# A decoder layer on eight cores: first weights in four loads, context work inside the first two head groups, the mask as a product, probabilities turned by 64-blocks

## The chip, the cores and the metric

The program runs on all 8 cores of one Trainium2 chip. Each core takes 128 of 1024 tokens (2 of 16 sequences of 64) and does the whole layer for them; the cores don't exchange data. The time is device microseconds of the slowest core, lower is better. A core has TensorE (PE, matrix products into PSUM), VectorE (DVE), ScalarE (ACT), GpSimd (POOL), and SyncE (SP), which here only issues transfers.

## The reference, cut to what matters

```python
x = layernorm(x)                                  # (16, 64, 512)
q, k, v = x @ w_q, x @ w_k, x @ w_v               # 32 query heads, 8 key/value heads, 128 wide
lk, lv = (x @ w_lq) @ w_lk, x @ w_lv              # latent keys and values, 32 heads
q, k, lk = rope(q), rope(k), rope(lk)
attn = causal_softmax(q, repeat(k, 4)) @ repeat(v, 4)
lat  = causal_softmax(q, lk) @ lv
x = x0 + attn @ w_o + lat @ w_lo
# cross attention over the context (8 heads of 64; softmax of keys over the sequence)
context = softmax(Wk ctx) (Wv ctx)^T;  out = context^T softmax(Wq xn);  out = Wo out + bo, normalised
# feed-forward: int4-quantised weights w_gate, w_up (1376 x 512), w_down, fp8-quantised activations
```

## The kernel before

Attention runs in KVH = 8 groups: one key/value head, four query heads, four latent heads. Per group and in this order TensorE computes the projections of the next group (q into PSUM bank PJ0, k and v into PJ1, latent values into PJ0, latent keys into PJ1), VectorE applies the rotary factors (`rope`, L784 to L805), POOL adds the two rotary parts (`add_rope`, L525), TensorE turns the heads (`turn_heads`, L1223) into the two banks TB and one quarter of S. VectorE copies the turned keys (`keys`, L807) and ScalarE the turned queries (`queries`, L663). TensorE computes the scores of both token halves into S (L1323). VectorE adds the mask, finds the row maximum and subtracts it (L896 to L900); ScalarE exponentiates (L702); VectorE sums, inverts and multiplies into `probs` (L913), a block-diagonal 128x128 tile per head whose zeros POOL wrote once. TensorE turns `probs` (L1339), ScalarE copies it to `pT`, TensorE multiplies by the values (L1349), ScalarE copies the result to `aT`. The output products (L1238) of a group run in the next one; those of group 7, and half of group 6, behind the last.

Feed-forward weights are prepared meanwhile. 68 "uses" (`SCHEDULE`, L135) are spread over the groups' places. A use is a turn (four transposes into one of two PSUM banks UB; VectorE reduction, scale, reciprocal and product; ScalarE rounding in two passes; POOL product; for rows a store to `scratch`) or a turn back (transposes, a ScalarE copy `hi`, a VectorE difference `lo`). TensorE may fill a bank when VectorE has finished with it two uses earlier (L1144 to L1149). `PLACES` and `PER_PLACE` (L172) say how many uses stand at which place of a group: one at each of 8 places, 12 in the last group. Each engine walks its own hand-written order and waits for semaphores.

Ahead of group 0 stands the context stage: U = Wv Wo, eight context key tiles (L1265), each with a VectorE maximum and a ScalarE exponential; the turned exponentials (L1278), four context sums (L1287) into S, and their product with U (L1316), which VectorE scales into `MT`. The projections of group 0 are interleaved with it; its scores wait until all of it is done.

SP issues the transfers in order (L446 to L486): constants, x, context, w_lq, three context weights, the projection weights of groups 0 and 1 (2560 KB and 256 KB each, two buffers), three of the output weights (1 MB) after POOL's first gathers and, for the third, the context sums, then by `lk_full` and `o_done`. POOL gathers w_gate and w_up (8 gathers of 128 rows of 1376 floats) once group 0's weights have landed, and the ring of w_down rows after the context sums.

## Time and profile before

| | us |
|---|---|
| median of 3 runs | 375.93 (374.88 to 384.45) |
| span of the profiled execution, slowest core | 363.8 |
| median of the runs less this span | 12.1 |
| TensorE busy | 303.0 |
| start of the scores of groups 0, 1, 2 | 49.7, 81.9, 110.3 |
| end of the last output product | 282.1 |

The span is that of one execution from its first to its last instruction. A product of fp32 operands has two records, a transpose and a bf16 product one.

### The profile page before, as it was taken

To read this page: it belongs to the slowest core of one execution; us is meant where nothing else is said; L and a number is where in the kernel's file an instruction comes from. 1 tells how busy PE (TensorE), PEld (TensorE's weight loads), DVE (VectorE), ACT (ScalarE), POOL (GpSimd) and SP (SyncE) were. 2 spreads that over 40 slices of the span, in tenths; PEclk is the share of its full clock that TensorE was granted. 3 is DMA by queue.
4 is the path that set the end of the run, shared out by engine and by line. 5 is a ranking of instruction groups with operands and counts; after the bars stand their busy time and mean duration, and the time that the engine had idled before them with its cause. 6 is when DMAs were issued, how large, how long until landed. Compare 5 with 4: busy or idle time off the path is not lost. (4 is left out here: it accounts for less than half of the span.)

```text
span 363.8 us, 4298 instructions; the slowest of 8 cores (357.7 to 363.8 us)
## 1 busy us (share of the span) xinstructions
PE 303.0 (83%) x1468; PEld 179.7 (49%) x1468; DVE 230.0 (63%) x512; ACT 130.6 (36%) x278; POOL 124.4 (34%) x129
## 2 busy tenths in 40 slices
PE   1977973959989979969979998989299779969974
PEld 1534452635655655645646655655274236635431
DVE  2224427697788797867577957453545784675882
ACT  1514300372454363444244163332253495003110
POOL 2054171242435442454233165236220158120230
PEclk9989998787999999998998999999789999989999
DMA  7999999575159859379629648516610100000001
GB/s 191 321 330 327 326 348 325 189 209 195 48 182 271 302 182 309 140 238 291 251 82 316 238 106 318 197 31 213 249 53 0 29 2 0 2 0 0 2 1 38
DMA packets 13358, 62.32 MB, mean 171 GB/s; under 512 B 1840, under 2 KB 2368, under 8 KB 10256
## 3 DMA queue, kind: packets, MB, share of 16 engines
q1 hardware_dynamic: 6448, 42.22, 35.6%
q0 software_dynamic: 3776, 14.11, 12.1%
q10 hardware_dynamic: 3104, 5.64, 4.1%
q8 instruction: 13, 0.21, 0.2%
q14 instruction: 17, 0.14, 0.2%
HBM read 56.06 MB, written 5.90 MB: 170 GB/s over the span
## 5 line engine op out<-in xcount | busy, mean ns | idle before, releaser
L1196 PE MATMUL PJ<-qkv_room,xT 128*128 128x512 f32 (+1 forms) x192 | 78.2, 552 | 2.7 <-ACT ring L680 2.7
L1238 PE MATMUL O<-wo,early 128*128 128x512 f32 x128 | 61.7, 609 | 0.0
L541 POOL TENSOR_TENSOR unit<-unit,u_scale 128x512 f32<-128x512 f32 (+2 forms) x34 | 36.2, 1066 | 58.4 <-ACT unit L642 58.2
L1196 PEld LDWEIGHTS PJ<-qkv_room,xT 128*128 128x128 f32 x192 | 36.3, 200 | 33.4 <-issue 28.0
L533 POOL TENSOR_TENSOR roped<-rope 128x512 f32<-128x512 f32 (+1 forms) x24 | 23.9, 997 | 68.0 <-DVE rope L801 67.8
L640 ACT ACTIVATE unit<-unit 128x512 f32<-128x512 f32 (+2 forms) x34 | 20.8, 613 | 43.1 <-DVE unit L833 43.0
L1238 PEld LDWEIGHTS O<-wo,early 128*128 128x128 f32 x128 | 22.6, 195 | 17.3 <-issue 17.3
L839 DVE TENSOR_TENSOR w_room<-UB,w_room 128x512 f16<-128x512 f32 (+1 forms) x22 | 14.8, 678 | 24.0 <-ACT w_room L621 23.9
L827 DVE TENSOR_REDUCE u_rec<-UB 128x32 f32<-128x512 f32 (+2 forms) x34 | 22.6, 665 | 6.5 <-PE UB L1165 4.1
L496 POOL DMA_INDIRECT ring<-scratch,bits x22 | 21.9, 994 | 13.7 <-PE UB L1179 7.8
L621 ACT ACTIVATE early<-TB 128x512 f32<-128x512 f32 x32 | 17.3, 592 | 20.6 <-PE TB L1339 13.1
L833 DVE TENSOR_TENSOR unit<-UB,u_rec 128x512 f32<-128x512 f32 (+2 forms) x34 | 22.8, 671 | 1.2
L839 DVE TENSOR_TENSOR wd_room<-UB,wd_room 128x512 f16<-128x512 f32 (+2 forms) x16 | 8.0, 521 | 24.5 <-ACT wd_room L621 24.5
L642 ACT ACTIVATE unit<-unit 128x512 f32<-128x512 f32 (+2 forms) x34 | 20.9, 615 | 1.1
L798 DVE TENSOR_TENSOR rope<-PJ,const 128x512 f32<-128x512 f32 (+1 forms) x24 | 13.2, 550 | 9.2 <-PE PJ L1196 7.9
L1339 PE MATMUL TB<-const,probs 128*128 128x128 f32 x64 | 9.8, 304 | 10.7 <-DVE probs L913 10.7
L621 ACT ACTIVATE vals<-PJ 128x128 f32<-128x128 f32 (+1 forms) x16 | 6.9, 432 | 32.6 <-PE PJ L1196 32.6
L588 POOL TENSOR_TENSOR qkv_room<-qkv_room,vals 128x512 f32<-128x512 f32 x7 | 7.3, 1042 | 29.1 <-DVE vals L970 29.1
L1156 PEld LDWEIGHTS UB<-const,w_room 128*128 128x128 f32 (+1 forms) x88 | 11.4, 149 | 10.5 <-issue 6.5
L1349 PE MATMUL TB<-early,vals 128*128 128x128 f32 x128 | 16.5, 285 | 0.0
L1179 PEld LDWEIGHTS UB<-const,ring 128*128 128x128 f32 (+1 forms) x88 | 11.1, 148 | 10.8 <-issue 5.8
L913 DVE TENSOR_TENSOR probs<-s_sb,bits 64x512 f32<-64x512 f32 x16 | 15.7, 980 | 0.4
(230 smaller groups left out, 534.1 us busy)
## 6 DMA issues: line engine op xcount, KB each, us to landing
qkv_room<-w_qkv SPq DMA_DIRECT2D x8, 2560.0 KB
wo<-w_o SPq DMA_DIRECT2D x16, 1024.0 KB
scratch<-unit ACTq DMA_DIRECT2D x20, 256.0 KB, 7.3
wlk<-w_lk SPq DMA_DIRECT2D x8, 256.0 KB
scratch<-unit ACTq DMA_DIRECT2D x2, 192.0 KB, 8.2
ring<-scratch,bits POOLq DMA_INDIRECT x22, 6.7
const<-constants SPq DMA_DIRECT2D x1, 266.5 KB, 2.8
X_sb<-x SPq DMA_DIRECT2D x1, 256.0 KB, 3.9
```

Source lines behind the costliest of these rows:

```text
L496: return pool.indirect_dma_start(out=out, out_offset=None, in_=table, in_offset=bass.IndirectOffsetOnAxis(ap=idx, axis=0))
L533: nc.gpsimd.tensor_tensor(M.roped[:, lo:lo + w], M.rope1[:, src], M.rope2[:, src], ALU.add).then_inc(s["roped"], 1)
L541: nc.gpsimd.tensor_tensor(unit, unit, spread(M.u_scale[0:n, u % UNIT_SLOTS, 0:w // BLK], w // BLK), ALU.mult)\
L621: return nc.scalar.activation(dst, src, ACT.Copy, scale=scale)
L640: nc.scalar.activation(unit, unit, ACT.Copy, scale=WS, bias=ROUND).then_inc(s["raised"], 1)
L642: nc.scalar.activation(unit, unit, ACT.Copy, bias=-ROUND).then_inc(s["rounded"], 1)
L827: own.link(V.tensor_reduce(rec, bank, AX.X, ALU.max, apply_absolute_value=True))
L833: V.tensor_tensor(blocks(unit_of(M, u)[0:n, 0:w]), bank, spread(rec, nb), ALU.mult)\
L839: ins = V.tensor_tensor(lo, bank, hi, ALU.subtract)
L1196: ins = T.matmul(out, lhs[:, k, :], rhs[:, k, :], start=(k == 0), stop=(k == KT - 1))
L1238: ins = T.matmul(M.O[:, :], M.aT[:, g % 2, kind * GROUP + h, :], M.wo[:, q % WO_SLOTS, h, :], start=(q + h == 0), stop=(q == 2 * KVH - 1 a ...
L1349: ins = T.matmul(M.TB[:, kind * GROUP + h, :], M.vals[:, g % 2, lo:lo + HD], M.pT[:, 2 * h + kind, :], start=True, stop=True)
```

## The change

- Group 0's weights arrive in four transfers (queries 1 MB, keys and values, latent keys, latent values), each with its semaphore, ahead of the context and its weights. Group g > 0 still has one.
- Context key tiles, exponentials, sums and product are written between the steps of groups 0 and 1. These two groups have no place for uses but 3 to 6 of group 1 (six uses); groups 2 to 6 have ten at seven places, in the order 2, 2, 1, 1, 2, 1, 1; the last has 12.
- Latent keys are projected before latent values, so POOL's sums of the next group come before place 2.
- The mask is a bf16 product of an identity with the mask into S, on which the score products accumulate; VectorE reads the scores from PSUM for the maximum and the subtraction.
- Probabilities stay in one 128x512 tile. Each 64x64 block is turned by a product with a 64x64 identity (16 products instead of 8 transposes). The weighted values are ten products over 64 rows.
- ScalarE copies the turned keys, before the queries. The maxima of row scales are taken at the end from all kept scales, not as a running maximum.
- POOL's gathers of w_gate wait for group 1's weights and stand behind group 0's rotary sums, those of w_up behind group 1's, the ring behind the turned exponentials. The first three output weights wait for nothing.
- Buffers move so that this is free of overlap (context tiles in the w_down room, exponentials in `unit`).

The core of the diff; what is left out is buffers and the same order on ScalarE and VectorE:

```diff
-PLACES = 8
-PER_PLACE = [1] * (PLACES * (KVH - 1)) + [1, 1, 2, 2, 2, 2, 1, 1]
+PLACES = 7
+PER_PLACE = [0] * PLACES + [0, 0, 0, 2, 2, 1, 1] + [2, 2, 1, 1, 2, 1, 1] * (KVH - 3) + [1, 1, 2, 2, 2, 2, 2]
...
+            c = GROUP * HD
+            for name, cols in (("first_q", slice(0, c)), ("first_kv", slice(c, c + 2 * HD)), ("first_lk", None),
+                               ("first_lv", slice(c + 2 * HD, QKV))):
+                if cols is None:
+                    sp.dma_start(M.wlk[:, 0], D["w_lk"][0]).then_inc(s[name], 16)
+                else:
+                    sp.dma_start(M.wqkv[:, 0, :, cols], D["w_qkv"][0][:, :, cols]).then_inc(s[name], 16)
+
...
+            pool.wait_ge(w_ld[1], 32)
+            gather_rows(0)
             for g in range(KVH):
+                ahead = g + 1 < KVH
+                if ahead:
+                    add_rope(g + 1, 0)
+                for place in (0, 1):
+                    for v in uses_at(g, place):
+                        at_use(v)
+                if ahead:
+                    add_rope(g + 1, 1)
+                    add_rope(g + 1, 2)
+                if g == 0:
+                    gather_rows(1)
+                    pool.wait_ge(s["eT_full"], KT)
+                    for q in range(RING):
+                        fill_ring(q)
+                for place in range(2, PLACES):
                     for v in uses_at(g, place):
                         at_use(v)
 
@@ -657,67 +683,91 @@
                 act.wait_ge(s["lv_full"] if kind else s["kv_full"], g + 1)
...
 
             def queries(g):
                 act.wait_ge(s["T_full"], g + 1)
+                copy(M.keys[:, 0, :], M.S[:, 0:P])
+                copy(M.keys[:, 1:, :], TB1).then_inc(s["kT_rdy"], 1)
                 copy(M.qT[:, :, :], TB0).then_inc(s["qT_rdy"], 1)
+
...
+            def shift_scores(g):
+                dve.wait_ge(s["S_full"], g + 1)
+                own.link(V.tensor_reduce(M.rmax[:, 0, :], Ssc, AX.X, ALU.max))
+                V.tensor_tensor(M.s_sb[:, :, :], Ssc, M.rmax[:, 0, :].unsqueeze(2).to_broadcast([P, HK, SEQ]),
+                                ALU.subtract).then_inc(s["shifted"], 1)
+
+            def normalise(g):
+                dve.wait_ge(s["exp_done"], g + 1)
+                own.link(V.tensor_reduce(M.rmax[:, 1, :], M.s_sb[:, :, :], AX.X, ALU.add))
+                own.link(V.reciprocal(M.rmax[:, 1, :], M.rmax[:, 1, :]))
+                V.tensor_tensor(M.s_sb[:, :, :], M.s_sb[:, :, :], M.rmax[:, 1, :].unsqueeze(2).to_broadcast([P, HK, SEQ]),
+                                ALU.mult).then_inc(s["p_rdy"], 1)
+
...
+            def scores(g):
+                pe.wait_ge(s["qT_rdy"], g + 1)
+                pe.wait_ge(s["kT_rdy"], g + 1)
+                if g == 0:
+                    pe.wait_ge(s["bits16"], 2)
+                T.matmul(Ssc, M.ident16[:, :], M.mask16[:, :].unsqueeze(1).to_broadcast([P, HK, SEQ]), start=True, stop=False)
+                for h in range(GROUP):
+                    for b in range(NB):
+                        ins = T.matmul(Ssc[half(b), h:HK:GROUP, :], M.qT[:, h, half(b)], M.keys[:, 0:h + 2:h + 1, half(b)],
+                                       start=False, stop=(h == GROUP - 1))
+                ins.then_inc(s["S_full"], 1)
+
+            def turn_probabilities(g):
+                pe.wait_ge(s["p_rdy"], g + 1)
+                for a in range(HK):
+                    for b in range(NB):
+                        ins = T.matmul(M.TBh[half(b), 0, a, :], M.s_sb[half(b), a, :], ident[half(b), half(b)],
+                                       start=True, stop=True)
+                ins.then_inc(s["PT_full"], 1)
+
+            def weighted_values(g):
+                pe.wait_ge(s["pT_rdy"], g + 1)
+                pe.wait_ge(s["v_rdy"], 2 * g + 2)
+                for h in range(1 + GROUP):
+                    rows = slice(0, GROUP) if h == 0 else slice(GROUP + h - 1, GROUP + h)
+                    for b in range(NB):
+                        ins = T.matmul(M.TBh[:, b, rows, :], M.vals[half(b), g % 2, h * HD:(h + 1) * HD],
+                                       M.pT[half(b), rows, :], start=True, stop=True)
+                ins.then_inc(s["AV_full"], 1)
...
+            pe.wait_ge(s["cT_rdy"], 1)
+            context_keys(0)
+            context_keys(1)
+            turn_heads(0)
+            pe.wait_ge(s["U_rdy"], 1)
+            scores(0)
+            context_keys(2)
+            projection(1, 0)
+            for n in (3, 4):
                 context_keys(n)
+            projection(1, 1)
+            turn_probabilities(0)
+            projection(1, 2)
+            context_keys(5)
+            weighted_values(0)
+            for n in (6, 7):
                 context_keys(n)
+            projection(1, 3)
             turn_exponentials(0)
+            turn_heads(1)
+            context_sums(0)
             turn_exponentials(1)
+            scores(1)
+            projection(2, 0)
+            context_sums(1)
             turn_exponentials(2)
+            projection(2, 1)
+            turn_probabilities(1)
+            context_sums(2)
             turn_exponentials(3)
+            projection(2, 2)
             context_sums(3)
+            weighted_values(1)
+            projection(2, 3)
+            context_product()
+            out_projection(0, 0)
+            uses(1, 3)
+            uses(1, 4)
+            turn_heads(2)
+            out_projection(0, 1)
+            for g in range(2, KVH):
                 ahead = g + 1 < KVH
+                scores(g)
                 if ahead:
                     projection(g + 1, 0)
                 uses(g, 0)
+                out_projection(g - 1, 0)
                 uses(g, 1)
                 if ahead:
                     projection(g + 1, 1)
+                else:
+                    out_projection(g - 1, 1)
+                turn_probabilities(g)
                 if ahead:
                     projection(g + 1, 2)
                 uses(g, 2)
+                if ahead:
+                    out_projection(g - 1, 1, range(GROUP // 2))
+                weighted_values(g)
                 if not ahead:
                     break
                 uses(g, 3)
                 projection(g + 1, 3)
                 uses(g, 4)
+                turn_heads(g + 1)
+                out_projection(g - 1, 1, range(GROUP // 2, GROUP))
                 uses(g, 5)
                 uses(g, 6)
 
             uses_left = [v for place in range(3, PLACES) for v in uses_at(KVH - 1, place)]
+            heads = [(KVH - 1, kind, h) for kind in range(2) for h in range(GROUP)]
             for i, (step, kind, h) in enumerate(heads):
+                for v in uses_left[2 * i:2 * i + 2]:
                     use(v)
                 if i == len(heads) - 3:
                     turn_columns(1)
```

## Rows read from the trace of the kernel before

**Rows 1.** The page: span and cores; busy time by engine.
```profile
span 363.8 us, 4298 instructions; the slowest of 8 cores (357.7 to 363.8 us)
...
PE 303.0 (83%) x1468; PEld 179.7 (49%) x1468; DVE 230.0 (63%) x512; ACT 130.6 (36%) x278; POOL 124.4 (34%) x129
```

**Rows 2.** Busy time by stretch: us, each engine (records), granted clock, DMA share, GB/s.
```profile
0.00:110.29 110.29, 83.74 (x393) 50.13 (x394) 60.71 (x136) 38.55 (x73) 38.62 (x47) 0.92 0.78 250
110.29:249.10 138.81, 127.36 (x608) 79.17 (x608) 99.04 (x215) 56.40 (x109) 56.41 (x57) 0.98 0.64 212
222.82:249.10 26.28, 24.98 (x125) 15.64 (x124) 13.69 (x28) 9.02 (x20) 10.27 (x11) 1.00 0.42 136
249.10:282.10 33.00, 26.15 (x125) 16.48 (x126) 15.14 (x32) 11.15 (x19) 6.86 (x7) 0.90 0.40 138
282.10:363.80 81.70, 65.70 (x345) 33.94 (x342) 55.14 (x130) 24.48 (x79) 22.51 (x20) 0.97 0.03 8
```

**Rows 3.** TensorE's waits, whole span; last row 82 to 250: total, times, longest.
```profile
PE S L1228 <- POOL roped L533: 13.8, 7, 3.5
PE TB L1339 <- DVE probs L913: 10.7, 3, 5.9
...
PE S L1228 <- POOL roped L533: 11.8, 6, 3.5
```

**Rows 4.** TensorE in order of time: start, us to the last end, records (x).
```profile
20.27 5.37 PE L1196 MATMUL PJ<-qkv_room,xT 128*128 128x512 f32 x8 [2.71 <-ACT ring L680]
...
62.88 1.97 PE L1339 MATMUL TB<-const,probs 128*128 128x128 f32 x8 [5.89 <-DVE probs L913]
...
114.85 0.60 PE L1156 MATMUL UB<-const,w_room 128*128 128x128 f32 x4
115.29 3.60 PE L1238 MATMUL O<-wo,early 128*128 128x512 f32 x8
...
121.21 1.09 PE L1339 MATMUL TB<-const,probs 128*128 128x128 f32 x8 [0.15 <-DVE probs L913]
122.14 3.60 PE L1196 MATMUL PJ<-qkv_room,xT 128*128 128x512 f32 x8
```

**Rows 5.** Busy time by stretch: of TensorE alone, then of all engines.
```profile
64.60:70.10 5.50, 5.50 (x11) 0.64 0.71 252
...
50.00:60.00 10.00, 6.99 (x38) 4.30 (x34) 3.10 (x6) 0.80 (x2) 3.78 (x4) 1.00 1.01 345
```

**Rows 6.** TensorE in order of time: forms near those of the change.
```profile
8.06 1.09 PE L1138 MATMUL TB<-const,s_sb 128*128 128x128 f32 x4 [8.06 <-DVE s_sb L781]
...
11.91 1.98 PE L1257 MATMUL UB<-early 64*64 64x64 f32 x32
...
45.57 1.16 PE L1316 MATMUL UB<-early 64*128 64x128 f32 x16 [0.70 <-ACT early L621]
...
281.95 3.21 PE L1131 MATMUL TB<-idle 128*128 128x512 bf16 x14
```

**Rows 7.** VectorE, 82 to 250 us, by form: busy us, mean ns.
```profile
L833 DVE TENSOR_TENSOR unit<-UB,u_rec 128x512 f32<-128x512 f32 x22 | 15.2, 691 | 0.8
...
L913 DVE TENSOR_TENSOR probs<-s_sb,bits 64x512 f32<-64x512 f32 x12 | 12.6, 1050 | 0.3
...
L832 DVE RECIPROCAL u_rec<-u_scale 128x32 f32<-128x32 f32 x22 | 7.8, 353 | 0.8
```

**Rows 8.** ScalarE by form, 0 to 52, then 82 to 250 us.
```profile
L680 ACT ACTIVATE ring<-O,bits 128x512 f32<-128x512 f32 x3 | 2.1, 687 | 10.3 <-DVE bits L853 8.8 <-issue 1.5
...
L640 ACT ACTIVATE unit<-unit 128x512 f32<-128x512 f32 x22 | 13.8, 629 | 28.9 <-DVE unit L833 28.9
...
L621 ACT ACTIVATE qT<-TB 128x512 f32<-128x512 f32 x6 | 3.5, 591 | 6.5 <-PE TB L1230 6.5
```

**Rows 9.** POOL by time; DMA issues by line, median us to landing.
```profile
21.05 1.03 POOL L496 DMA_INDIRECT w_room<-w_gate,bits  x1 [13.42 <-DMA wlk<-w_lk]
...
ring<-w_downT,bits POOLq DMA_INDIRECT x11, 18.0
```

## What the change will do to the time

> **What bounds the kernel now.** I read the head of the page first: the spans of the eight cores differ by 6 us and the slowest sets the time [rows 1]. The profiled execution's span is 363.8 us; the median of the runs is 375.93, so about 12.1 us lie around the span. I keep these 12.1 and forecast the change of the span. Next, on the same page, the busy times: TensorE 303 of 363.8 us, VectorE 230, ScalarE 131. So the question is where TensorE's 61 idle us lie and what its half-speed stretches cost. The busy time by stage answers it [rows 2]. Until the scores of group 2 (110.29) TensorE is idle 26.6 us; in groups 2 to 6 it is idle 11.5 us in 138.8; the last group and the output products take 33.0, of which 6.9 idle; the rest, 81.7 us of cross attention and feed-forward, isn't touched.
>
> The waits by line name the idle time [rows 3]: 13.8 us before the heads are turned (POOL's rotary sum comes late) and 10.7 before the probabilities are turned, 5.9 of it in group 0 and most of the rest in group 7; the first product starts at 8.06 [rows 6]. Idle time has a second price. After 5.9 idle us the probabilities' turn took 1.97 us against 1.09 in group 2 [rows 4], and over 64.6 to 70.1 us the granted clock was 0.64 of full, so mostly the lower of its two levels, 1.2 and 2.4 GHz [rows 5]. The first query product, after a wait of 2.7, took 5.37 against 3.60 for the same form in group 2 [rows 4]. Adding such excesses over group 2's durations along the timeline (six runs of products before 110.29) I estimate 7.7 us up to there, about 3 in groups 2 to 6 and 2.2 in the last stage.
>
> **The front (before the scores of group 2).** The 83.7 busy us less 7.7 of slow clock are 76.0 us of work. What leaves it: before, 16 weight uses were done by then (eight places in each of two groups), now six. A use is four transposes, 0.44 us from start to start (114.85 to 115.29) [rows 4]; ten are 4.4 us. Weighted values: before 16 records of 128 columns; at the spacing of the transposes' double (two records for one, 0.93 us for 8 transposes) that is about 1.8 us a group. Now they are products over 64 rows in two halves. The nearest row is the context product, also 64*128 in two halves: 16 records of 128 columns in 1.16 us, about 68 ns from start to start [rows 6]. The same 2048 record-columns at that rate are 1.1 us; with some as long runs of 256 I take 1.0, so -0.8 a group. Bounds: 0.9 to 1.8. The mask product is one bf16 record of 512 columns: fourteen such took 3.21 us, so +0.23 [rows 6]. The turned probabilities become 32 records of 64x64 instead of 8 transposes (0.93 us a group, 121.21 to 122.14) [rows 4]. The nearest row is the U product, 32 records 64x64 in 1.98 us. It ran while four transposes took 1.09 us [rows 6] instead of 0.60 [rows 4], so at about half rate; at full rate it is 1.0. I take 0.95, no change, and keep 2.0 as the upper bound: +1 us a group. ScalarE then copies one block of 512 columns instead of two (0.59 less), which nobody waits for: TensorE has a latent key product, a use and half an output product in between, 3.0 us, against 0.8 for turn and copy.
>
> Here a page speaks against the change. The Trainium skill, TensorEngine Tiling (Array Packing), Restrictions, says that column tiling excludes TensorE's transpose mode for fp32 and that two row tiles can't use one PSUM bank at the same time. The new turn writes both halves to one bank, so by that page it would go half after half. The sum would then be 1 us a group higher, which is the upper bound above; no row here has this diagonal form.
>
> So the front's work is 76.0 - 4.4 - 2x0.8 + 2x0.23 = 70.5 us after the first 8.1 idle: 78.6. Now the stalls, from a schedule by hand with the durations of [rows 4, 7, 8]. The first weights: today group 0's weights are one transfer of 2560 KB, and POOL, which waits for this group's loads, goes on at 21.05 [rows 9]. In the change constants, x, w_lq and the 1 MB of queries come first, 1.8 MB; at the 345 GB/s moved over 50 to 60 us [rows 5] that takes 5.3 us from an issue near 2, so they land near 9. The bound on the other side is 20, as now, if the transfers share the engines evenly. TensorE is ready at about 12, so the product starts there instead of 20.27. U, context keys 0 and 1 and the turned heads end near 28. Scores 0 wait for ScalarE, which has two context exponentials (0.69 each, and some 0.2 to read the sum) and three copies (0.59, 0.59 and some 0.3 for the 128 columns) to do: 2.8 us. In group 1 the third copy of exponentials stands before the normalisation in VectorE's order: 0.8. The four uses in places 3 and 4 come back to back with two PSUM banks; each first-of-pair wait is a turn on VectorE (reduction and product over 512 columns, 0.69 each, reciprocal 0.35, scale some 0.2: 1.93 us), together 3.2. The copies before scores 2 wait for the last of these: 1.2. With small waits of 2 that is 10 us of stalls, and I add 2.5 us of slow clock (7.7 for 18.5 idle us before, less in proportion and for shorter waits). Scores 2 start at 78.6 + 12.5 = 91 instead of 110.3: **-19 us**. All the context work lies inside this sum; what covers its waits is the projection of groups 1 and 2 between its steps. On SP's queue the third weight load (2.8 MB) is issued after group 0's last product, near 25, and three output weights (3 MB) no longer wait for the gathers and the context sums but follow it at once. On POOL's queue eight weight gathers of about 1.2 us each stood ahead of its first rotary sum [rows 9]; now four (2.8 MB) follow group 0's sums and four those of group 1. So 8.6 MB are queued near 25, 25 us at 345 GB/s, to about 50, and the load for group 2 is needed near 54: it just fits, and costs nothing while that holds. POOL's eight gathers into the ring come after the last turned exponentials (65 us in the schedule); use 2 needs the first four, issued by 70 and, at the 18.0 us of median landing [rows 9], there by 88, where TensorE wants it at 79. I take the landing as shorter, because the median was measured while the DMA engines were fully used (share 1.01 [rows 5]); the 9 us are a bound.
>
> **Groups 2 to 6.** Work a group: 25.0 us (group 6, 24.98 busy [rows 2]) + 2 more uses 0.87 + 0.23 - 0.8 = 25.3. POOL's sum comes earlier in the group, so the 11.8 us before the turned heads in this stage go [rows 3]. What is late next: two uses in a place with two PSUM banks. In group 3 the order is turn, back, turn, down-turn ... TensorE reaches the fourth at +8.2 us, but its bank belongs to the back, whose ScalarE copy stands behind the rounding of the turn (two passes of 0.63 [rows 8]), whose ratio waits for shift, normalise and rope on VectorE: free at +10.3, a stall of 2.1. In place 4 a pair is turned just before the heads, and ScalarE has to finish these units before it copies the keys (now its own, 0.9, off VectorE) and the queries (0.59). Group 4, from the end of its scores: TensorE turns the pair (a back, then a row turn) by +21.6 and the heads by +22.7; VectorE waits for ScalarE's copy of the back, ends it at 22.8 and the turn at 24.7; ScalarE rounds until 26.0 and copies until 27.5; TensorE has done half an output product and two uses by 25.3 and waits 2.3 for the queries. In the same way the scores wait 2.4, 1.2, 2.3, 2.0 and 0 us in groups 2 to 6 (group 6 has only backs), and the first kind adds 2.1 in group 3 and 1.0 in group 5: 11.0. So 5x25.3 + 11 + 2.5 of slow clock = 140 us against 138.8: **+1**. VectorE has less to do in the chain itself: the mask add (some 0.7), two multiplications of 64 rows (1.05 each) for one near 0.7, the two copies of keys (some 0.9), about 3.0 us a group against two more uses, 2.5 [rows 7].
>
> **Last group.** 33.0 us, less 6.9 idle, less 2.2 slow, are 24.0; with mask and values 23.4. Output products of group 6 now stand before the probabilities, cover for its wait of some 4.8 us (6.9 us of products); without that cover it is back. Pairs of backs need about 2.1 us against 1.74 of TensorE work, with the column maximum over 704 instead of 64 columns about 2 us of stalls in all: 25.5, **-7.5**.
>
> **Sum.** 363.8 - 19.3 + 1.2 - 7.5 = 338.2; with 12.1 around it 350 us.
>
> **The rivals.**
> - *The loop's waits vanish too* (backs and copies find their slots): 11 + 2.5 less, 337 us. For it: ScalarE and VectorE are idle much of the loop (busy 99 and 56 of 138.8 us [rows 2]). Against it: their order is fixed. 15%.
> - *The front gains only half*: the first piece lands near 20 or the load for group 2 or the ring's gathers come 8 to 9 us late, because transfers share the engines; or the 64-block turn costs 1 us a group. Either gives 8 to 10 us back: 359. For it, POOL's wait until 21.05. 18%.
> - *No change within 2%*: both of these and loop waits half again as long: 370. 10%.
> - *Slower*: the waits of place 4 in full. If VectorE enters it with a backlog, two turns and two roundings and the copies follow one another, 2x(1.93 + 1.26) + 1.5 = 7.9 us with TensorE idle, and each such wait lowers its clock (+1.5). Five groups of 25.3 + 7.9 + 1.5 are 173.5 against 138.8, +34.7; the sum is 350 + 33.5 = 383. It decides from 6.6 us of waits a group above my 2.7. Against it: VectorE is busy 20 us a group on average (99 in five [rows 2]) and loses as much as it gains. 5%.
>
> **How the numbers follow.** My forecast has 52%, its own range 342 to 357. The range reaches into the first two rivals: 336 to 364, with some 2 in 10 outside. Two per cent is 7.5 us, about what a measurement of this kernel tells from no change: faster (under 368.4) 52 + 15 + 18 = 85%, same 10, slower 5.
>
> **What would show it.** First query product near 12 us; scores 2 near 91; groups of 28 us with no wait before the turned heads but waits for ScalarE's query copy or u_lo; turned probabilities 0.95 us for 32 records (2.0 if half after half); values 1.0; the last scores to the end of the output products 25.5; the rest 81.7. A load or gather named as releaser on TensorE, or groups over 33 us, would prove me wrong.

## The result, and the profile after

| | before | after |
|---|---|---|
| median of the runs made together (lowest to highest), us | 380.19 (374.88 to 385.52) | 362.74 (362.62 to 366.11) |
| span of the profiled execution, slowest core | 363.8 | 361.0 |
| core 0 of that execution: up to the scores of group 2 | 107.6 | 96.6 |
| groups 2 to 6 | 138.7 | 153.1 |
| last group, to the last output product | 28.8 | 26.9 |
| rest | 82.9 | 82.6 |

The ratio after/before is 0.966, 95% interval 0.963 to 0.969: 3.4% faster, about 13 us against the shown median of 375.93. I had forecast 350, 26 us faster.

In many executions of either kernel some cores have a granted clock of about 0.81 over long stretches and take longer; in those where every core's mean clock was at least 0.925, the old kernel took 367.05 to 372.83 us (15 of the 32 executions in the sets of the experiments, median 369.45) and the changed one 362.62 to 366.11 (five, median 362.75). By these the gain is 1.8%; the 3.4% rests on old executions of 374.88 and 375.93 us, above all fifteen.

The busy times on the page stand against [rows 1]:

```profile
span 360.6 us, 4709 instructions; the slowest of 8 cores (355.8 to 361.0 us)
...
PE 308.0 (85%) x1700; PEld 175.2 (49%) x1700; DVE 206.7 (57%) x458; ACT 131.8 (37%) x286; POOL 123.8 (34%) x131
```

The busy time by stretch of the slowest core (5) answers to [rows 2]. The stretches are the front, groups 2 to 6, the last group and the rest; the columns are those of [rows 2].

```profile
0.00:97.17 97.17, 81.30 (x411) 45.13 (x412) 36.81 (x85) 29.23 (x59) 32.06 (x41) 0.89 0.93 294
97.17:252.09 154.92, 139.70 (x795) 83.75 (x792) 100.69 (x214) 67.33 (x130) 63.76 (x65) 0.94 0.57 189
252.09:278.40 26.31, 25.00 (x156) 13.94 (x153) 13.86 (x30) 10.82 (x19) 5.66 (x6) 1.00 0.48 146
278.40:361.00 82.60, 66.15 (x345) 33.78 (x343) 55.28 (x132) 24.51 (x79) 22.51 (x20) 0.98 0.03 8
```

The front is 13 us shorter (110.3 to 97.2) and the last group 6.7, but groups 2 to 6 took 154.9 us where they took 138.8: 16 us go back. In the waits of TensorE in groups 2 to 6 the rotary sum of [rows 3], 11.8 us, is gone; these stand in its place:

```profile
PE S L1344 <- ACT qT L647: 6.3, 4, 1.9
PE UB L1223 <- DVE unit L875: 1.9, 2, 1.1
PE UB L1207 <- DVE wd_room L881: 1.9, 1, 1.9
PE UB L1216 <- DVE wd_room L881: 1.7, 1, 1.7
PE UB L1216 <- DVE unit L875: 1.3, 1, 1.3
```

L1344 is the mask product, the first of the scores; it waits for ScalarE's copy of the turned queries. The others are uses waiting for a PSUM bank that VectorE hasn't read; with the smaller ones not shown they make 8.7 us. ScalarE in order of time shows why the copy is late at the end of group 2: two pairs of roundings (L666, L668) in a row, then the three copies.

```profile
123.09 0.63 ACT L666 ACTIVATE unit<-unit 128x512 f32<-128x512 f32 x1 [1.89 <-DVE unit L875]
123.75 0.63 ACT L668 ACTIVATE unit<-unit 128x512 f32<-128x512 f32 x1
...
125.02 0.63 ACT L666 ACTIVATE unit<-unit 128x512 f32<-128x512 f32 x1 [0.63 <-DVE unit L875]
125.68 0.63 ACT L668 ACTIVATE unit<-unit 128x512 f32<-128x512 f32 x1
126.21 0.26 ACT L647 ACTIVATE keys<-S 128x128 f32<-128x128 f32 x1
126.37 0.59 ACT L647 ACTIVATE keys<-TB 128x512 f32<-128x512 f32 x1
126.85 0.60 ACT L647 ACTIVATE qT<-TB 128x512 f32<-128x512 f32 x1
```

TensorE in order of time, the places that the forecast named; they answer to [rows 4] and [rows 6]:

```profile
11.47 7.55 PE L1247 MATMUL PJ<-qkv_room,xT 128*128 128x512 f32 x16 [0.60 <-DMA qkv_room<-w_qkv]
...
29.78 0.58 PE L1344 MATMUL S<-mask,ident 128*128 128x512 bf16 x1 [2.62 <-ACT qT L647]
30.29 1.98 PE L1347 MATMUL S<-keys,qT 128*64 128x128 f32 x16
32.20 2.07 PE L1308 MATMUL UB<-wd_room 64*128 64x512 f32 x2
34.20 6.40 PE L1247 MATMUL PJ<-qkv_room,xT 128*128 128x512 f32 x8
...
72.12 1.54 PE L1365 MATMUL TB<-pT,vals 64*128 64x256 f32 x20 [1.35 <-ACT pT L647]
73.59 5.40 PE L1247 MATMUL PJ<-qkv_room,xT 128*128 128x512 f32 x8
...
110.71 1.15 PE L1355 MATMUL TB<-const,s_sb 64*64 64x64 f32 x32
111.79 1.12 PE L1275 MATMUL PJ<-wlk,lqT 128*128 128x512 f32 x2
...
115.00 1.54 PE L1365 MATMUL TB<-pT,vals 64*128 64x256 f32 x20
116.47 0.66 PE L1207 MATMUL UB<-const,w_room 128*128 128x128 f32 x4
```

The first product starts at 11.5, as forecast. But after a wait of 2.6 us the projection at 34.20 took 6.40 us instead of 3.70, 1.7 times as long: mostly the lower level of the clock, longer than I had allowed.

### The profile page after: what moved, and what is told of

The parts are those of the page before. It is cut to its first block and busy times, and to the rows that moved or that the text cites. A ratio compares the mean times of both kernels' runs of the same rounds, so it can differ in the third digit from the quotient of the medians.

```text
span 360.6 us, 4709 instructions; the slowest of 8 cores (355.8 to 361.0 us)
## 1 busy us (share of the span) xinstructions
PE 308.0 (85%) x1700; PEld 175.2 (49%) x1700; DVE 206.7 (57%) x458; ACT 131.8 (37%) x286; POOL 123.8 (34%) x131
## 5 line engine op out<-in xcount | busy, mean ns | idle before, releaser
L1247 PE MATMUL PJ<-qkv_room,xT 128*128 128x512 f32 (+1 forms) x192 | 80.8, 568 | 1.4 <-DMA qkv_room<-w_qkv 1.4
L1299 PE MATMUL O<-wo,aT 128*128 128x512 f32 x128 | 60.2, 602 | 0.1
L666 ACT ACTIVATE unit<-unit 128x512 f32<-128x512 f32 (+2 forms) x34 | 20.9, 615 | 71.4 <-DVE unit L875 71.3
L556 POOL TENSOR_TENSOR unit<-unit,w_scale 128x512 f32<-128x512 f32 (+1 forms) x22 | 23.3, 1058 | 34.4 <-ACT unit L668 34.4
L1299 PEld LDWEIGHTS O<-wo,aT 128*128 128x128 f32 x128 | 22.8, 194 | 19.6 <-issue 19.1
L875 DVE TENSOR_TENSOR unit<-UB,u_rec 128x512 f32<-128x512 f32 (+2 forms) x34 | 22.8, 672 | 1.2
L668 ACT ACTIVATE unit<-unit 128x512 f32<-128x512 f32 (+2 forms) x34 | 20.9, 614 | 1.1
L1207 PE MATMUL UB<-const,w_room 128*128 128x128 f32 (+1 forms) x88 | 14.2, 285 | 6.1 <-DVE MT L909 2.2
L556 POOL TENSOR_TENSOR unit<-unit,u_scale 128x512 f32<-128x512 f32 (+1 forms) x12 | 11.6, 967 | 20.6 <-ACT unit L668 20.6
L509 POOL DMA_INDIRECT ring<-w_downT,bits x11 | 10.5, 956 | 18.2 <-PE UB L1319 15.5
L647 ACT ACTIVATE w_room<-UB 128x512 f16<-128x512 f32 (+1 forms) x22 | 12.4, 588 | 10.2 <-PE UB L1230 10.2
L647 ACT ACTIVATE wd_room<-UB 128x512 f16<-128x512 f32 (+3 forms) x22 | 10.4, 493 | 15.3 <-PE UB L1319 9.1
L1365 PEld LDWEIGHTS TB<-pT,vals 64*128 64x128 f32 x160 | 11.2, 187 | 7.6 <-ACT pT L647 5.6
```

Source lines behind the costliest of these rows:

```text
L509: return pool.indirect_dma_start(out=out, out_offset=None, in_=table, in_offset=bass.IndirectOffsetOnAxis(ap=idx, axis=0))
L556: nc.gpsimd.tensor_tensor(unit, unit, spread(scale_of(M, u), w // BLK), ALU.mult)\
L647: return nc.scalar.activation(dst, src, ACT.Copy, scale=scale)
L666: nc.scalar.activation(unit, unit, ACT.Copy, scale=WS, bias=ROUND).then_inc(s["raised"], 1)
L668: nc.scalar.activation(unit, unit, ACT.Copy, bias=-ROUND).then_inc(s["rounded"], 1)
L875: V.tensor_tensor(blocks(unit_of(M, u)[0:n, 0:w]), bank, spread(rec, nb), ALU.mult)\
```

## The experiments

Stages are medians over the cores of the profiled execution whose mean granted clock was at least 0.94, called undisturbed below; "a core" is the median span of all such cores in all runs of the kernel. The experiments come from four sets of runs; beside them the old kernel had 360.4, 360.7, 360.8 and 361.3 us by this measure, so it can be compared between sets.

| | front | groups 2 to 6 | last | a core | time, median (lowest) |
|---|---|---|---|---|---|
| before, two profiles | 107.7, 108.0 | 138.6, 138.8 | 30.7, 29.9 | 361.1 | 375.27 (371.64) |
| after, two profiles | 96.3, 95.4 | 153.9, 154.9 | 26.6, 26.6 | 358.1, 358.9 | 362.74 (362.62), 371.76 (363.69) |
| e4, eight uses | 95.0 | 137.1 | 45.4 | 359.1 | 381.95 (370.91) |
| e1, ScalarE order | none at 0.94 | none | none | 363.0 | 386.15 (371.06) |
| e5, loop waits filled | 95.0 | 155.8 | 26.6 | 360.1 | 365.70 (363.70) |
| e6, one load | 102.9 | 153.9 | 26.7 | 366.6 | 379.36 (371.39) |
| e8, whole blocks | 95.0 | 158.0 | 26.8 | 362.4 | 377.42 (369.50) |
| e7, mask by VectorE | none at 0.94 | none | none | 359.3 | 374.34 (370.93) |
| e9, spread, two sets | 95.0, 94.3 | 150.4, 151.0 | 26.4, 26.6 | 356.4, 353.2 | 370.89 (360.73), 367.76 (360.08) |
| e3, keys by VectorE | 95.2 | 151.0 | 26.6 | 356.2 | 370.07 (362.59) |
| e10, spread further | 95.2 | 152.9 | 27.1 | 358.5 | 381.28 (380.05) |
| e12, front filled | 91.0 | 155.0 | 26.9 | 355.9 | 368.64 (366.49) |
| e11, spread and keys | 93.2 | 151.1 | 26.4 | 355.2 | 368.14 (359.27) |
| e13, all three | 92.7 | 150.9 | 26.4 | 353.9 | 368.13 (367.63) |

**Both kernels again.** After, unedited:

> The changed kernel unedited, as the measure for the others of this call on the same chip. Both theories: the cores' spans at a granted clock near 0.96 are 356 to 361 us; the scores of group 2 start at 96 to 98 and the last output product ends near 278; the time is the slowest core's span plus 1.6 us.

Before, unedited:

> The kernel before, unedited, to see its stages on every core of another execution. If my reading of the result is right (most of what the profiled cores gained comes from the front, the time of the runs is the slowest core's span plus 1.6 us): its slowest core's span lies about 1.6 us under its time, the stage of groups 2 to 6 takes 138 to 140 us on cores at clock 0.94 or more, and scores 2 start at 105 to 111. Where the granted clock is lower on all of a core, I expect this kernel to lose more than the changed one, since it has fewer waits: over 15 us. The rival, that the 12.1 us I put around the span are real, wants time minus slowest span near 12.

The changed kernel ran beside the old one at 371.76 against 384.97 us. The ratio is again 0.966, but it confirms little: all seven old executions and three of the four changed ones had cores with a mean clock under 0.90. Its profiled execution: spans 355.6 to 362.2, the slowest just above what I expected; scores 2 at 89.6 to 98.7, where I expected 96 to 98. For the old kernel, time less the slowest core's span was 1.6 us (376.32 and 374.7), so nothing near 12 lies around the span. Its stages came out as expected but for one core with scores 2 at 115.9; on its two cores at clock 0.88 and 0.89 groups 2 to 6 took 146.5. These cores took 374.3 and 374.7 us, 13 more than the undisturbed 361.1, where I expected over 15.

**e4: eight uses a group in 2 to 6 instead of ten.**

```diff
-... + [2, 2, 1, 1, 2, 1, 1] * (KVH - 3) + [1, 1, 2, 2, 2, 2, 2]
+... + [1, 1, 1, 1, 2, 1, 1] * (KVH - 3) + [3, 3, 4, 3, 3, 3, 3]
```

> The changed kernel with eight uses in each of groups 2 to 6 (1, 1, 1, 1, 2, 1, 1) and 22 in the last group, none left out. Theory (waits): the pairs at places 0 and 1 cause the waits for a PSUM bank (1.3 to 1.9 us a group); groups shrink by 0.9 us of work and 2 to 3 of waits and slow clock, 15 us over five groups, while ten more backs in the last group cost 4.4 us of TensorE and up to 10 with waits for the two banks: 355 to 362. Rival (work): only the 0.9 us of work a group moves, 4.4 us in all, into a last group bound by the banks: 363 to 370.

Groups 2 to 6 fell from 154 to 137.1 us, 1.6 less than before the change. Ten uses cost 17 us there, 1.7 each, though TensorE needs 0.44 for one. The theory had 15 us. The ten went to the last stage, 26.6 to 45.4: 1.9 each, where it had at most 1.4, so the time of 370.91 missed it (355 to 362) and lies just above the rival's 363 to 370. On core 1, groups 2 to 6 with their waits:

```profile
96.10:234.90 138.80, 129.92 (x756) 77.42 (x753) 94.09 (x200) 60.65 (x118) 55.02 (x55) 0.98 0.55 195
```

```profile
PE S L1344 <- ACT qT L647: 7.2, 4, 1.8
PE UB L1207 <- DVE unit L875: 0.8, 2, 0.4
```

The wait for a bank is nearly gone, the wait for the query copy is not: its 7.2 us take back more than half of the 11.8 that the earlier rotary sum gave. I lay it to the ScalarE copies, of which e3 shows a part, and to the place of the last pair, which no run shows alone.

**e1: ScalarE copies keys and queries before the roundings of place 4.**

```diff
-                uses(g, 4)
                 if ahead:
                     queries(g + 1)
+                uses(g, 4)
```

> The changed kernel with one edit: on ScalarE the copies of the turned keys and queries stand ahead of the uses of place 4, not behind. Theory (waits): in groups 3 to 7 TensorE waits 0.7 to 1.9 us for the query copy, because ScalarE first rounds the units of place 4, and runs at about half rate for 2 to 4 us after that. The wait should go (8 us in all) and most of the slow stretch after it (about 7): 350 to 355 us against 362.7; if the wait only moves to the two uses of places 5 and 6, whose bank is then late, 358 to 361. Rival (work): the groups are longer because they hold ten uses and dearer products; then nothing of this comes back, 361 to 363.

A miss of my theory. In groups 2 to 6 no wait for the query copy is left, only these:

```profile
PE UB L1207 <- DVE unit L875: 2.6, 2, 1.4
PE UB L1216 <- DVE wd_room L881: 2.3, 2, 1.8
PE UB L1223 <- DVE unit L875: 2.1, 2, 1.3
```

and yet its undisturbed cores took 363.0 us, 4 to 5 more than the changed kernel. The profile was taken at a clock of 0.81, with groups 2 to 6 at 170.0; the changed kernel's same code at 0.82 (core 2 of e12) took 163.8, with 4.6 us of waits for the query copy. The roundings now stand behind ScalarE's wait for the turned heads. That this makes the chain of the pair end later is how I read it; shown is that taking this wait away alone doesn't shorten the stage.

**e3: VectorE copies the keys behind the pair.**

```diff
+                if ahead:
+                    dve.wait_ge(s["T_full"], g + 2)
+                    V.tensor_copy(M.keys[:, 0, :], M.S[:, 0:P])
+                    V.tensor_copy(M.keys[:, 1:, :], TB1).then_inc(s["kT_rdy"], 1)
```

> Undoes one part in groups 2 to 6: VectorE copies the turned keys behind the pair of uses in place 4, as before, and ScalarE only the queries. My theory (the pair of uses in place 4 is what makes the scores wait, through both engines in turn): the scores still wait, for VectorE's copy or ScalarE's, 1.5 to 3 us a group, and the stage of groups 2 to 6 stays at 153 to 158 us. The rival (the copies of the keys on ScalarE are what delays the query copy): the scores' waits shrink by the 0.9 us of those copies in each group, stage 148 to 151.

The rival's number came: 151.0, with the wait for the query copy at 3.9 us instead of 6.3. The copies on ScalarE, a part of the change, cost about 3 us in all. The wait doesn't vanish, as theory had it, but it is at most 1.3 us a time, where the theory had 1.5 to 3 and a stage of 153 to 158.

**e9: no two uses in a row in places 0, 1 and 4.** The four uses of places 0 and 1 are kept apart by half an output product or a projection, and one use of place 4 stands on either side of the turned heads. ScalarE's order is that of e1: keys and queries are copied ahead of both uses. Of the edit only the part on place 4 is shown.

```diff
-                uses(g, 4)
+                two = list(uses_at(g, 4))
+                use(two[0])
                 turn_heads(g + 1)
+                use(two[1])
```

> The changed kernel with its ten uses a group no longer in pairs on TensorE: one after the query projection, one between the halves of the output product, one behind it, one after the key and value projection, and the two of place 4 on either side of the turned heads; ScalarE copies keys and queries ahead of the uses of place 4. Work and uses are the same. Theory (waits of pairs for two PSUM banks and for ScalarE's order, and the slow clock after them, make the loop long): the 15 us of such waits in groups 2 to 6 fall below 5, and groups 2 to 6 take 136 to 142 us instead of 155: 345 to 352. Rival (VectorE's and ScalarE's work a group is too much for any order): the waits move to other uses, 357 to 362.

> The first spreading, unedited, for a direct comparison on one chip. Theory: stage of groups 2 to 6 149 to 151 us on cores at clock 0.94 or more, front as in the changed kernel, so a time 2 to 5 us under the changed kernel's 362.7. Rival: its single good cores were luck, 154 us as in the changed kernel.

Groups 2 to 6 took 150.4 and 151.0, 3 to 4 us less. The first theory, 136 to 142, failed, and the time of 360.73 lies in its rival's range (357 to 362); the second expectation, 149 to 151, held. The waits before the scores are gone and others have grown (core 0 of the second set):

```profile
94.40:244.30 149.90, 134.20 (x795) 80.52 (x792) 100.15 (x214) 67.19 (x130) 64.57 (x66) 0.99 0.57 197
```

```profile
PE UB L1207 <- DVE unit L875: 6.4, 4, 2.8
PE TB L1365 <- ACT pT L647: 3.0, 3, 2.1
```

This row also bounds the work: 134.2 us busy at a clock of 0.99, of which some 1.7 are slow rows in group 3, where I had put 5x25.3 = 126.5.

**e10: spread further**, one use of place 1 moved to place 2, its second one behind the weighted values, both of place 4 behind the turned heads.

> The ten uses of a group stand one at a time: one of place 1 goes to place 2, the second use of place 2 behind the weighted values, both of place 4 behind the turned heads with one head's output product between them. If what the loop lost is the back-to-back pairs (theory): groups of 27 to 29 us, stage of groups 2 to 6 138 to 146 us, about 5 to 10 us less than with the first spreading (149.9). If the loss is the sheer number of uses, ten, through the chain of VectorE and ScalarE of some 2 us a use (rival): 148 to 152, the waits only move.

152.9, just above the rival's 148 to 152 and far from the theory's 138 to 146. One group of it took 35.2 us, with a use waiting 3.7 us for a bank. None of the orders tried hides ten uses; that in this one they collide with the scores' own work on VectorE is how I read it.

**e5: the wait before the scores filled** with eight bf16 products that nothing reads.

```diff
                 uses(g, 6)
+                keep_busy(8, M.PJ[0][:, :])
```

> The changed kernel with eight bf16 products of 512 columns (1.8 us, results unused, into a PSUM bank free there) at the end of each of groups 2 to 6, ahead of the wait for the query copy. Theory (the idle time costs clock as well): the wait is filled, not removed; the granted clock stays full after it and the score and query products take 1.1 and 3.6 us again instead of 1.5 to 2.0 and 4.5 to 5.2: 5 to 8 us less, 355 to 358. Rival (the slow stretches come from the load of all cores, not from the wait): they stay, and the eight products add up to 3 us where the wait was shorter: 363 to 366.

The rival's number, 363.7 us, but not its reason: on all eight cores groups 4 and 5 now ran at full clock, in 29.5 and 29.9 us, where the changed kernel's cores had 29.8 to 32.2 at clocks of 0.91 to 1.00. So the waits do bring slow stretches. But groups 3 and 6 of core 0 took 34.2 and 31.8, where the changed kernel's had 32.8 to 33.6 and 28.5 to 30.0 (the rows are groups 3 to 6):

```profile
126.80:161.00 34.20, 29.95 (x168) 18.00 (x169) 24.41 (x50) 14.68 (x28) 12.82 (x13) 0.95 0.61 205
161.00:190.50 29.50, 27.90 (x166) 16.54 (x164) 20.41 (x45) 13.79 (x27) 15.04 (x15) 1.00 0.69 238
190.50:220.40 29.90, 28.14 (x165) 16.43 (x165) 19.24 (x44) 13.19 (x30) 12.50 (x13) 1.00 0.67 239
220.40:252.20 31.80, 29.47 (x167) 17.98 (x168) 14.90 (x30) 11.50 (x23) 13.13 (x14) 0.95 0.46 151
```

In group 6 the wait before the scores had become a wait of 2.3 us of a use for its bank, and the 40 products took TensorE some 9 us in the five groups (an estimate, at the 0.23 us of [rows 6]).

**e12: two waits of the front filled**: ten such products before the scores of group 0, six before the weighted values of group 1.

```diff
             pe.wait_ge(s["U_rdy"], 1)
+            pe.wait_ge(s["rope_in"], 3)
+            keep_busy(10, M.PJ[0][:, :])
             scores(0)
```

> The changed kernel with TensorE kept busy in two waits of the front: ten bf16 products of 512 columns into PJ0 ahead of the scores of group 0 (their wait was 2.6 us) and six into UB0 ahead of the weighted values of group 1 (1.4 us). Nothing reads them. Theory (the waits cause the half-speed stretches): from the scores of group 0 to those of group 1 21.8 us on every core, where the changed kernel's cores had 21.8 to 26.5, most 25.1; and 2 us less from there to the scores of group 2 (38.4 to 39.5 for 40.3 to 41.0), so scores 2 start at 90 to 93 and the time is 3 to 5 us under the changed kernel's. Rival (which stretches are slow is no matter of these waits): the spread of 21.8 to 26.5 stays, and the time with it.

The clearest result for the front. The same work from the scores of group 0 to those of group 1 took 21.8 to 26.6 us on the sixteen cores of the two profiles of the changed kernel, 21.8 on three of them; here, and in e13, it took 21.7 to 21.9 on all sixteen. (e11, without the filling, had 21.8 on five of its eight.) The time, 368.64 with a ratio of 1.001 (0.996 to 1.006) to the old kernel beside it, doesn't show the gain; the undisturbed core does, with 355.9 us for 358.1 and 358.9. Core 0:

```profile
25.75 2.34 PE L1182 MATMUL PJ<-idle 128*128 128x512 bf16 x10
28.48 0.39 PE L1344 MATMUL S<-mask,ident 128*128 128x512 bf16 x1 [0.40 <-ACT qT L647]
28.80 1.09 PE L1347 MATMUL S<-keys,qT 128*64 128x128 f32 x16
29.82 1.12 PE L1308 MATMUL UB<-wd_room 64*128 64x512 f32 x2
30.88 3.70 PE L1247 MATMUL PJ<-qkv_room,xT 128*128 128x512 f32 x8
...
67.57 3.70 PE L1247 MATMUL PJ<-qkv_room,xT 128*128 128x512 f32 x8
...
77.97 0.65 PE L1207 MATMUL UB<-const,w_room 128*128 128x128 f32 x4 [1.98 <-DVE MT L909]
```

The scores of group 2 start at 89.5 to 92.7, the 91 that I had forecast. The second filling gave little: 39.5 to 41.7 us from scores 1 to scores 2, median 39.8 for 40.4 and 41.0, where I expected 38.4 to 39.5. The projection at 67.57 takes 3.70 us, but the first use then waits 1.98 us for VectorE's `MT`. In the changed kernel either the one or the other was there: core 5 had 5.40 us for the projection and a wait of 0.23 (below), core 0 had 3.70 and a wait of 1.99. `MT` sets the time in both.

```profile
84.65 0.66 PE L1207 MATMUL UB<-const,w_room 128*128 128x128 f32 x4 [0.23 <-DVE MT L909]
```

**e11 and e13: the partial cures together.**

> The spreading of the four uses of places 0 and 1 and of the pair of place 4, with the keys of groups 3 to 7 copied by VectorE between the two uses of place 4. Theory (the two cures remove different waits: pairs into two banks, and ScalarE's queue): stage of groups 2 to 6 at 146 to 149 us, against 149.9 to 153 for the spreading alone and 151 for the keys alone. Rival (both remove the same wait before the scores): 150 to 153.

> All three together: spreading, keys by VectorE, filled waits in the front. Theory: front 90 to 93, stage of groups 2 to 6 as in the run with spreading and keys, spans of undisturbed cores 346 to 352, time near 356. Rival: front 90 to 98 as before the filling, time 360 to 363.

Spreading and the keys on VectorE don't add up: 151.1 us for groups 2 to 6, the rival. With ten uses in a group the stage holds at 151. The front filling adds its part (92.7); an undisturbed core of e13 took 353.9 us, above the 346 to 352 that I expected. In each execution of e13 some cores had a mean clock near 0.89, and its time stayed at 368, so what it can reach wasn't shown. e9 and e11 are the best versions measured: lowest times 360.08 and 359.27, against 362.62 for the changed kernel and 367.05 for the old one beside e11 (ratio 0.979, 0.976 to 0.981).

**e6, e8, e7: three parts undone one at a time.** One load for group 0; probabilities as block-diagonal 128x128 tiles and values over 128 rows; mask added by VectorE.

> The changed kernel with group 0's projection weights in one transfer of 2560 KB again (latent keys still their own), at the same place in SP's order. It undoes the first part alone. Theory: the first query product starts at about 16 to 20 instead of 11.5 us and everything behind it moves by as much: 367 to 370. Rival (the chain behind, context weights and copies, sets the front anyway): 362 to 364.

> The changed kernel with the probabilities' part undone: block-diagonal 128x128 tiles from two VectorE multiplications of 64 rows, turned by eight transposes, two ScalarE copies, weighted values by eight products over 128 rows. Theory (the part is nearly neutral on TensorE, 2.6 us for turn and values against 2.7, and spares VectorE 1.3 and ScalarE 0.6 us a group): 2 to 8 us slower in the spans of the cores, through later bank waits. Rival (the 64-block turn costs TensorE more than it gives, changes of tile form included): the same or up to 3 us faster.

> The changed kernel with the mask added by VectorE again (one pass of 128x512 into SBUF, 0.7 us, ahead of the maximum) and no mask product (0.3 us). Theory (VectorE's order decides when the uses of places 0 and 1 give their banks back): 0.5 to 1 us a group slower, 3 to 6 us in all. Rival (VectorE's 0.7 us is covered and TensorE's 0.3 us counts): 1 to 3 us faster.

One load: scores 0 at 35.4 to 39.8 instead of 28 to 32, a core 8 us slower; about 7 us of the front's gain are the four loads. The first query product waits 7.23 us for its weights:

```profile
18.43 5.99 PE L1246 MATMUL PJ<-qkv_room,xT 128*128 128x512 f32 x7 [7.23 <-DMA qkv_room<-w_qkv]
```

Whole blocks: a core 3.5 us slower, as expected, groups 2 to 6 at 158.0: the 64-blocks are worth 3 to 4 us. Mask by VectorE: 359.3 us a core against 358.9, and groups 2 to 6 at a clock of 0.81 165.5 to 167.0 against 163.8 to 164.8 in e12. The mask product gives 2 us at most; my expectation of 3 to 6 us was wrong. VectorE is busy 100.7 of the stage's 154.9 us and takes it with little loss.

## Why the prediction was right or wrong

The forecast span was 338.2, core 5 had 361.0: 22.8 us too little. By its own terms:

| term | forecast | measured | miss |
|---|---|---|---|
| front: work | 70.5 | 72.1 | +1.6 |
| front: idle, with the first wait | 18.1 | 15.9 | -2.2 |
| front: slow clock | 2.5 | 9.2 | +6.7 |
| groups 2 to 6: work | 126.5 | 132.5 | +6.0 |
| groups 2 to 6: waits | 11.0 | 15.2 | +4.2 |
| groups 2 to 6: slow clock | 2.5 | 7.2 | +4.7 |
| last group | 25.5 | 26.3 | +0.8 |
| rest | 81.7 | 82.6 | +0.9 |

The slow clock of the front is the sum of the excesses of the slow rows (2.7 at 34.20, 1.7 at 73.59, and so on); work is busy time less slow clock; for groups 2 to 6 I take the 134.2 us of e9 less the 1.7 of its slow rows (3.23 us for 1.89 and 0.99 for 0.60), an estimate.

**The step that failed** is groups 2 to 6, "+1": they cost +16. Three of its terms were too small. Work, 1.2 us a group: the weighted values take 1.47 us from start to start instead of 1.0, the turned probabilities 1.08 instead of 0.95, the mask 0.32 instead of 0.23, and two more uses 1.1 (25.3 busy in e4's groups, 26.5 in e9's, at full clock) instead of 0.87; some 0.2 stays unexplained. The base was right: the old groups at clock 1.00 had 24.6 to 25.1. Waits: the kinds were right, not their shares. The scores waited 6.3 us for the query copy, less than my 7.9; the uses waited 8.7 us for banks, where I had 3.1 in two groups. That term, the second use of a pair, is the one that I undersized. Slow clock: I thought that waits of 2 us would hardly lower it. At bottom I priced a moved use by its 0.44 us on TensorE and two single stalls; e4 gives 1.7. The rival "slower, place 4 in full" had the same mechanism at 7.9 us a group; it came at 3.0.

**The front** was right in its steps: first product at 11.5 (12), scores 0 at 29.8 after a wait of 2.6 (2.8), stalls of uses 1.4 and 1.3 (3.2 in all), no load or gather as a late releaser but 0.6 us at the first product. It missed 91 by the slow clock, 9.2 us for 2.5. Scaling the 7.7 us before by idle time gives 4.2; the rest I took off for shorter waits, for which no row spoke. e12 shows that one wait of 2.6 us carried up to 4.8 us of it, and that it is a draw between cores.

**The last group**, 25.5 against 26.3, was near, in part by luck: 25.0 us of work at full clock for 23.4, and 1.3 of waits for 2.

**The rivals.** The time fell near "the front gains only half" (359), but by none of its mechanisms: the first weights were there at 11.5, no later load held TensorE, and the turn took 1.08 us. The longer loop waits, 15.2 for 11, are those of "no change" (370), whose other two conditions didn't come.

**The 12.1 us around the span** were no such thing. In the executions listed the time is the slowest core's span plus 1.3 to 2.0 us, mostly 1.6 (two of e8 had 2.6 and 3.4); the profiled execution of before was simply shorter than the median. Without that term I would have written 340, so it hid 10.5 us of the miss. It also means that the figure of 3.4% is one of slowest cores: stage by stage the two kernels are nearly equal (core 0 had 357.9 before and 359.2 after), and the median core gained 2 to 3 us. In the profile of before cores 4 to 7 took 32.6 to 33.8 us for the last group and cores 0 to 3 28.8; in its second profile the spans ran from 357.5 to 369.5 on the cores with a clock above 0.93. After, the last group takes 26.5 to 27.7 in both profiles. Lowest against lowest, 362.6 from one set and 367.05 from another, the change gives 1.2%.

**The turned probabilities.** The Trainium skill, TensorEngine Tiling (Array Packing), Restrictions and Gotchas, says that different row tiles can't access one PSUM bank simultaneously; read as a rule of time, that agreed with the forecast's bound of 2.0 us. The trace differs: 32 records of 64 columns took 1.08 us, 0.53 ns a column. The context keys, whose halves go to two banks (24.90 and 24.91 below), need 1.06 us for four records of 512 columns, 0.52 ns a column, and the full 128-row form some 0.84 (3.44 us for eight records of 512, 116.96 to 120.40). So halves in one bank were as fast as halves in two.

```profile
24.90 0.69 PE L1308 MATMUL O<-wd_room 64*128 64x512 f32 x1
24.91 0.69 PE L1308 MATMUL UB<-wd_room 64*128 64x512 f32 x1
...
25.96 0.33 PE L1289 MATMUL S<-const,roped 128*128 128x128 f32 x1
```

**What stays open**: how much of the 17 us for ten uses is VectorE's order and how much the two PSUM banks (no run has a third bank), why e10's order is worse in group 3, what e1's order lengthens, and what the two kernels do beside each other with no core at the lower clock.

## What to carry to other kernels

Work that is moved from one stage to another doesn't cost its busy time there but what its chain through the other engines costs: ten uses of 0.44 us of TensorE took 1.7 us each. Price a move by what the stage holds of that chain, and see where the stage stops getting shorter (151 us here) before looking for a better order. Put products that nothing reads into a wait that stands ahead of long work with no other wait in it (up to 4.8 us here); where another wait follows soon, the gain was lost there. Compare kernels of several cores stage by stage on cores with a like clock, and don't take the difference of a median and one execution for an overhead: here it was chance.

## What the runs showed of the hardware

- **A wait of 2.6 us can cost 0 to 4.8 us more.** The same work after the same wait took 21.8, 23.5, 25.1 or 26.5 us from core to core; at 26.5 the granted clock of the stretch was 0.81, with products of 6.40 instead of 3.70 us, so partly its lower level, 1.2 GHz; at 21.8 it was 1.00. At that clock the changed kernel's order lost only 9 us in groups 2 to 6 (163.8 for 154.9): TensorE's busy time grew by 17.3 us, from 139.7, which held half-speed stretches, to 157.0, and its waits shrank from 15.2 to 6.8.

The projection (core 5 of e1) and the stage (core 2 of e12):

```profile
125.70 4.38 PE L1247 MATMUL PJ<-qkv_room,xT 128*128 128x512 f32 x8
```

```profile
90.80:254.60 163.80, 157.00 (x795) 93.49 (x792) 101.14 (x214) 68.19 (x130) 63.89 (x65) 0.82 0.55 180
```

- **Change of form.** A group of four transposes took 0.66 us behind a product of another tile form (116.47) and 0.60 behind the same (120.40), but 0.66 behind a wait as well (125.04), so the form isn't shown to be the cause. The weighted values, ten products over 64 rows, took 1.47 us where e8's eight products over 128 rows took 1.89 (116.38 to 118.27), so less than the halving of 128 to 64 rows suggests.
